# Attention passes ahead of the transposes of the gated rows, in each third of an expert tile

## What was changed

In `tile_third` the call of the attention's part moves up two lines, between gate/up and the transposes of the gated rows. The order of the other engines' instructions stays.

```diff
                 gate_up(m, n, k, first)
+                if attention is not None:
+                    attention()
                 if started or 3 * j + k >= 2:
                     hidden_transposed(3 * j + k - 2, (k + 1) % 3)
-                if attention is not None:
-                    attention()
                 if started or j >= 1:
                     down_third(m if n else m - 1, (n - 1) % GROUP, k)
```

## What the kernel has to compute

```python
x = x + layernorm(attn(layernorm(x)))          # q, k, v, out: relu(x @ W.T + b); softmax over 256 keys
logits = xf @ router_w.T                       # xf = layernorm(x)
top_v, top_i = top_k(logits, 2); probs = softmax(top_v)
g = einsum('th,efh->etf', xf, gate_w)          # F = 688
u = einsum('th,efh->etf', xf, up_w)
y = einsum('etf,ehf->eth', silu(g) * u, down_w)
out = einsum('te,eth->th', combine, y)
x = x + layernorm(out)
```

## Baseline

| | |
|---|---|
| time, median of 3 | 689.91 us (689.66 to 690.48) |
| the profiled execution, its own time | 686.39 us |
| its span | 684.3 us |
| TensorE (PE) busy | 566.8 us, 83% |
| VectorE (DVE) busy | 422.3 us, 62% |
| ScalarE (ACT) busy | 401.9 us, 59% |
| TensorE busy from 320 to 420 us, at granted clock 1.00 | 94.49 us |
| TensorE busy from 420 to 520 us, at granted clock 0.98 | 88.28 us |
| TensorE busy from 540 to 600 us (no attention), at granted clock 1.00 | 60.00 us |

### One profiled run, no edit

The page is one execution under the profiler, slowest core; times in us unless marked ns, Lnnn a source line. Parts: engine busy times, 40 slices in busy tenths (PEclk is TensorE's granted clock), DMA queues, the critical chain, the costliest instruction groups (busy, mean ns, idle before and its releaser), DMA issues. The chain is left out here.

```text
span 684.3 us, 14574 instructions
## 1 busy us (share of the span) xinstructions
PE 566.8 (83%) x3454; PEld 435.6 (64%) x3454; DVE 422.3 (62%) x1992; ACT 401.9 (59%) x1123; POOL 271.4 (40%) x334
## 2 busy tenths in 40 slices
PE   4666573999999999999899999989898999999800
PEld 2333341677777777878677787767676778888600
DVE  3889898767777767767777777666341222222156
ACT  5877664667575757667575657566353444444336
POOL 3012244054544544353545535353474322332244
PEclk9987976799999999999999999999999999999955
DMA  4543764465657666766666666666566688767588
GB/s 151 173 145 114 209 226 140 121 151 147 155 152 154 157 152 148 166 148 152 148 150 159 157 156 144 150 159 162 137 158 140 168 223 219 158 164 157 114 273 226
DMA packets 78718, 110.82 MB, mean 162 GB/s; under 512 B 9632, under 2 KB 43552, under 8 KB 78640
## 3 DMA queue, kind: packets, MB, share of 16 engines
q1 hardware_dynamic: 61152, 89.43, 44.9%
q0 software_dynamic: 17488, 20.47, 18.8%
HBM read 82.98 MB, written 26.88 MB: 161 GB/s over the span
## 5 line engine op out<-in xcount | busy, mean ns | idle before, releaser
L834 PE MATMUL bank<-arena 128*128 128x256 f32 (+1 forms) x852 | 223.3, 385 | 0.9 <-ACT arena L653 0.9
L813 PE MATMUL bank<-gu_wide,xT_buf 128*128 x568 | 177.4, 434 | 1.1 <-ACT xT_buf L648 0.6
L1339 DVE TENSOR_TENSOR arena<-arena,bank 128x256 f32<-128x256 f32 (+1 forms) x213 | 82.4, 388 | 153.8 <-ACT arena L642 152.8
L642 ACT ACTIVATE arena<-bank 128x256 f32<-128x256 f32 (+1 forms) x213 | 78.1, 367 | 157.9 <-PE bank L813 157.7
L834 PEld LDWEIGHTS bank<-arena 128*128 128x128 f32 (+1 forms) x852 | 145.7, 191 | 13.2 <-ACT arena L653 1.2
L559 POOL DMA_INDIRECT expert_sum<-y_buf,meta x71 | 112.6, 1586 | 17.7 <-issue 9.1
L813 PEld LDWEIGHTS bank<-gu_wide,xT_buf 128*128 128x128 f32 x568 | 104.0, 193 | 18.3 <-issue 1.5
L500 POOL TENSOR_TENSOR ln_std<-ln_var,half 128x2 bf16<-128x2 bf16 x48 | 40.8, 849 | 170.7 <-DVE ln_var L1063 84.1
L653 ACT ACTIVATE arena<-bank 128x128 f32<-128x128 f32 (+1 forms) x426 | 94.0, 276 | 4.6 <-PE bank L822 4.6
L536 POOL TENSOR_TENSOR pace<-half 128x1 bf16<-128x1 bf16 x87 | 18.8, 216 | 183.1 <-ACT y_buf L663 133.4
L822 PE MATMUL bank<-identf,arena 128*128 128x128 f32 (+1 forms) x426 | 81.7, 273 | 3.0 <-DVE arena L1339 3.0
(11 more groups left out here) (195 smaller groups left out, 894.7 us busy)
## 6 DMA issues: line engine op xcount, KB each, us to landing
arena<-in_down_dram SPq DMA_DIRECT2D x213, 256.0 KB, 2.9
arena<-in_gate_up_dram SPq DMA_DIRECT2D x16, 512.0 KB, 4.0
tile_rows<-dispatched SPq DMA_DIRECT2D x71, 65.0 KB
work<-in_base_dram SPq DMA_DIRECT2D x32, 128.0 KB, 2.7
out_dram<-work POOLq DMA_DIRECT2D x16, 256.0 KB, 2.6
expert_sum<-y_buf SPq DMA_DIRECT2D x16, 256.0 KB, 3.8
gu_narrow<-expert_sum SPq DMA_DIRECT2D x8, 512.0 KB, 7.2
arena<-in_gate_up_dram SPq DMA_DIRECT2D x16, 176.0 KB, 3.4
```

The source lines that it names most:

```text
L642: act.activation(gated[k], ps_gu[k][:, 0:w], ACT.Silu).then_inc(s_gated, 1)
L813: last = pe.matmul(ps_gu[k][:, 0:w], x[:, n % 2, q // parts], weights.rearrange("p a n -> p (a n)"), start=(q == 0), stop=(q == CHUNKS * p ...
L834: last = pe.matmul(ps_out, hT[0:size, K % 2, q, :], down_w[0:size, K % DOWN_SLOTS, q * DIM:(q + 1) * DIM], start=(k == 0 and q == 0), stop ...
L1339: dve.tensor_tensor(gated[k], gated[k], ps_gu[k][:, w:2 * w], ALU.mult).then_inc(s_h, 1)
```

## Forecast, written ahead of the run

TensorE was taken to set the pace, idle about 1.6 us of a 31 us round. Longer waits (2.3 us) plus later ScalarE copies (0.3 us) less absorption (0.6 us) gave +2.0 us: 691.9 us, range 690.0 to 693.6 us.

## On the chip

The kernel now needs 0.58% more time.

| | before | after |
|---|---|---|
| time, median of 12 runs | 689.36 us (686.64 to 690.62) | 692.26 us (690.45 to 696.05) |
| ratio after to before | | 1.0058, 95% interval 1.0037 to 1.0079 |
| the profiled execution, its span | 684.3 us | 689.4 us |
| TensorE (PE) busy | 566.8 us | 568.2 us |
| ScalarE idle ahead of its copies of the transposed rows (line 653) | 4.6 us | 42.8 us |

The change made the kernel slower by 0.58%, about 4 us. The ratio is taken over all runs and is not the quotient of the two medians, which differ by 2.9 us. On a second chip the kernel took 1.0040 (1.0020 to 1.0060) of before.

A forecast was written before the change was run, and what follows sets the result against it.

The forecast's parts named there:

- The longer wait at p = 7: TensorE, p = 7: 0.21 us of useful transposes run behind the wait for VectorE's quotients, lengthening its 1.26 us by that much.
- Eleven rounds at 0.21 us make 2.3 us: Softmax wait at p = 7: its 0.21 us growth costs the kernel that much in each of eleven rounds, 2.3 us.
- The absorption by that short wait: Waits of about 0.3 us ahead of the row transposes: if another engine ends them, a later TensorE waits less; 0.6 us off.
- The rival of the prediction: Short waits ahead of the row transposes swallow the whole delay in nearly every round, ending at 690.3 us.
- ScalarE's later copies of the transposed rows: ScalarE, p = 4: copies 0.44 us later, nearly all absorbed by 0.43 us idle; costs 0.03 us a round, 0.3 us in all.

## Looking back

### Why the prediction was right, and where it was not

The prediction named slower, 691.9 us, and 690.0 to 693.6 us; measured were 692.26 us and a ratio of 1.0058 (1.0037 to 1.0079). Direction and place came out. That the size did too is in part luck: the largest term of the sum, 2.3 us, for the most part did not occur, and a cost that stood in no term took its place.

The main cause of the loss is the swap at p = 7, where the softmax transposes wait for VectorE: made there alone it took 1.0033 (1.0010 to 1.0055) of before, made everywhere else 0.9997 (0.9970 to 1.0023). What costs there is most likely stretches at half the clock behind TensorE's longer idle time; that step is supported by the runs below and not shown.

*The longer wait at p = 7* (useful transposes that ran ahead of the wait for the softmax quotients run behind it afterwards, and the idle grows from 1.26 us by 0.21 us): right. The trace after shows 1.45 to 1.49 us in nearly every round. That this place decides was right as well, by the two ratios above.

*"Eleven rounds at 0.21 us make 2.3 us"*: this step failed. The 0.21 us don't reach the end of a round. Nine rounds of the traces lost 0.58 us together. With 0.21 us of useless transposes put between the end of the wait and the softmax transposes, in the old order, the kernel was not slower: 685.83 us against 688.93. The wait for the next token rows, 6.36 us (median) behind the softmax transposes, takes the delay up.

*The absorption by that short wait* (0.6 us taken off): the mechanism was right and its size too small; it takes up most of the 2.3 us. The rival of the prediction, that it swallows the delay in nearly every round, is what the ordinary rounds show. But the time of 690.3 us that it would have meant was not what was measured, because of a cost in no term of the sum.

*The missing term, most likely the main part of the loss: the longer idle time of TensorE is followed more often by a stretch at half the clock.* Where it is, the granted clock is 0.51 to 0.55 behind the wait, close to the lower of the two levels (1.2 of 2.4 GHz), and the down matmuls take 1.91 us instead of 1.03 us. With the swap at p = 7 alone it then takes 7.88 us instead of 6.21 to 6.40 us from the softmax transposes to the row transposes of p = 10, about 1.5 us more, and the trace lists no wait of TensorE there: its own work is slower. Three traces with an idle of about 1.47 us have five of them in 33 rounds; five traces with about 1.25 us have two in 55. That is 1.3 more in an execution, or some 1.9 us (an estimate from these counts), of a loss of 2.3 to 4.0 us. With seven stretches in all the counts are few: by chance alone they would differ this much about one time in ten. The Trainium skill, page "TensorE: Matmul & The Clock Gate", section "A second HAM failure mode: psum-queue depth-cycling", tells of a kernel in which a TensorE that is often idle for moments between groups of matmuls goes back and forth between its two clocks, and loses throughput by it; the trace agrees so far, with a granted clock of 0.51 to 0.55 behind idles of 1.24 to 1.71 us in these seven rounds.

The test of this term was the new order with 0.21 us of useless transposes ahead of the wait, so that the idle is 1.25 us as before. The whole change then took 1.0009 (0.9987 to 1.0032) of before; without them, on another chip, 1.0040 (1.0020 to 1.0060). The swap at p = 7 alone took 0.9972 (0.9954 to 0.9991); without them, on another chip, 1.0033 (1.0010 to 1.0055). The loss goes, as the theory of the longer idle says, but the test does not single the idle out. Two such transposes behind the wait, in the old order and with the idle unchanged, made the kernel before 0.47% faster (0.9953, 0.9929 to 0.9978), and the gains here are 0.31% and 0.61%: useless transposes at this place may gain as much by themselves, for a reason that stays open. The kernel before with two of them ahead of its wait, which would tell the two apart, was not run. The granted clock over whole executions doesn't decide either: it was 0.930 in the mean of twelve with the swap at p = 7 alone and 0.933 in 35 of the kernel before beside them, but 0.929 in twelve with the swap everywhere else, which lost nothing. So the place is shown, as far as differences of 0.3% can be told apart in this kernel; that the length of the idle, by the clock, makes the loss there is argued.

*ScalarE's later copies of the transposed rows* (0.03 us a round): right in the ordinary rounds, where p = 4 to p = 7 takes 7.87 us instead of 7.85 us; the idle time ahead of the weighted copy was used up to the last hundredth. The step missed the last round, where the same effect has no idle time to use: the copy, a table load, the exponential and a silu each come about 0.87 us later, and the stretch takes 24.04 us instead of 23.03 us. The other thirds gain it back: 6.84 us for 6.90 us from p = 1 to p = 4.

What else speaks against a clean account: with useless transposes that filled the idle almost wholly there was no half-clock stretch behind p = 7, and yet the whole change took 1.0040 and the kernel before 1.0034 of before. Their mean granted clock, 0.934 and 0.933, was that of the kernel before (0.933), so a lower clock doesn't explain this loss. Their waits for the token rows were longer (up to 1.69 us), for a reason that stays open. Useless transposes can thus move this kernel by 0.3 to 0.5% on their own, either way, which is the size of the loss itself.

### What to carry to other kernels

Where an engine must wait in the midst of its work, put what is ready ahead of the wait, even a fifth of a microsecond; what it saves need not be its own duration, which the next wait may swallow. Before a delay is multiplied by the rounds, look for the next wait in the round and ask what ends it: here a wait that hangs on a DMA took up a delay of 0.21 us. Ask also what a longer idle time may bring on behind it, such as a lower clock. Single rounds at the edge, where some stages are missing, need a look of their own. And before a cause is read from useless work that takes a loss away, put the same useless work into the kernel before.

### What the runs showed that was not expected

- An idle time of 1.33 to 1.72 us (mostly 1.47 us) on a TensorE that is otherwise busy for 94% of the time was in five of 33 cases followed by a granted clock of 0.51 to 0.55. At 1.16 to 1.51 us (mostly 1.25 us) it was two of 55.
- The down weights' and token rows' loads share SyncE's order: a row load was issued 1.3 us later (4.36 us for 3.05 us) because the load ahead of it in the queue waits for down matmuls that ran at half the clock. TensorE, slowed as well, did not wait for those rows.
- A change of table between silu and the exponential takes 1.28 us on ScalarE, so a late copy in front of it held up the next silu by all of its delay. The Trainium skill, page "ScalarE: Activation LUTs", section "What ACT_TABLE_LOAD costs", gives about 1283 ns for the load; the trace agrees, with 1.28 us. The drain of about 1380 ns that the section adds for a switch doesn't show here: the exponential starts 1.29 us after the load does.
- From one round to the next the wait for the token rows at p = 10 varied between none and 0.73 us in the rounds of the kernel before that have a softmax, and up to 1.69 us in other kernels: kernels that differ by 0.3% can't be told apart by one trace.
